# Up and down products of a routed expert layer as plain float32 products, without a split in high and low parts

## What was changed

The tiles of the weights hold float32 and are what the loads write. Each product is one product of float32 operands instead of three of float32r; x is copied once, by VectorE, and h once, by ScalarE. All passes over the weights that made high and low parts are gone, and so are the register values that told TensorE how far the split had to be. The token's share multiplies the result y (128 x 128) instead of h (128 x 512). The shares are taken for four blocks at a time, and the recurrence begins at block 3 instead of 5. The results read back have a tile of their own. The order of the weights' loads is: all of w1 and w3 and a quarter of w2 ahead of the store of the normalised rows, the rest of w2 behind it. The core of the diff (semaphores left out):

```diff
-        HI, LO = 0, 1
-        split = sb("split", [P, 2, 3 * E * F], F32R)
-        raw = split[:, LO, :].bitcast(F32)
+        w13_sb = sb("w13_sb", [P, 2 * E * F])
+        w2_sb = sb("w2_sb", [P, E * F])
...
-        xg_hi = sb("xg_hi", [P, 2, P], F32R)
-        xg_lo = sb("xg_lo", [P, 2, P], F32R)
+        xgT = sb("xgT", [P, 2, P])
+        y_back = sb("y_back", [P, TOP_K, T])
...
-        hT_hi = sb("hT_hi", [P, 2, F], F32R)
-        hT_lo = sb("hT_lo", [P, 2, F], F32R)
+        hT = sb("hT", [P, 2, F])
...
-        y_back_at = [raw[:, k * T:(k + 1) * T].rearrange("p (t d) -> p t d", d=D) for k in range(TOP_K)]
+        y_back_at = [y_back[:, k, :].rearrange("p (t d) -> p t d", d=D) for k in range(TOP_K)]
...
-        xgT_ps, y_ps, h_ps = bank[5][:, 0:P], bank[6][:, 0:2 * P], bank[7][:, 0:S]
+        xgT_ps, y_ps, h_ps = bank[5][:, 0:P], bank[6][:, 0:P], bank[7][:, 0:S]
...
-        y_of = [y_ps] * (NB - 1) + [up_ps[NB % 2][:, 0:2 * P]]
+        y_of = [y_ps] * (NB - 1) + [up_ps[NB % 2][:, 0:P]]
...
-        FIRST = 5
+        FIRST = 3
         def beside(c, phase):
...
+            for m, g in PIECES[2:]:
+                weights_in(m, g)
...
-            for g in (1, 2):
-                for m in SPLIT_ORDER:
-                    weights_in(m, g)
...
-            for m in SPLIT_ORDER:
-                weights_in(m, 3)
+            for g in (1, 2, 3):
+                weights_in(W2, g)
...
-            def low_part(m, g):
-                if g < 3:
-                    pool.wait_ge(hi_by_act, 3 * g + SPLIT_ORDER.index(m) + 1)
-                else:
-                    pool.wait_ge(hi_by_dve, SPLIT_ORDER.index(m) + 1)
-                if m == W3:
-                    pool.wait_ge(w1_lo_ready, g + 1)
-                done = nc.gpsimd.tensor_tensor(split[:, LO, piece(m, g)], raw[:, piece(m, g)],
-                                               split[:, HI, piece(m, g)].bitcast(F32), ALU.subtract)
-                if m == W1:
-                    done.then_inc(w1_lo_ready, 1)
-                else:
-                    done.then_inc(up_split if m == W3 else down_split, 2)
             def gather(b):
...
-            pool.wait_ge(xn_by_dve, 3)
-            for m in SPLIT_ORDER:
-                low_part(m, 0)
-            low_part(W1, 1)
-            low_part(W3, 1)
...
-            low_part(W2, 1)
-            for g in (2, 3):
-                for m in SPLIT_ORDER:
-                    low_part(m, g)
...
-            high_part(W1, 0)
...
-            high_part(W3, 0)
-            high_part(W2, 0)
-            high_part(W1, 1)
-            high_part(W3, 1)
...
-            high_part(W2, 1)
-            for m in SPLIT_ORDER:
-                high_part(m, 2)
             def candidate(r):
...
-            def xg_high(c):
-                need(act, xgT_ps_ready, c)
-                need(act, up_done, c - 2)
-                nc.scalar.activation(xg_hi[:, c % 2, :], xgT_ps, ACT.Copy).then_inc(xg_hi_ready, 1)
             def gate(c):
...
-            def hT_high(c):
+            def turned_h(c):
...
-                nc.scalar.activation(hT_hi[:, c % 2, :], hT_of[c][:, :], ACT.Copy).then_inc(hT_hi_ready, 1)
+                nc.scalar.activation(hT[:, c % 2, :], hT_of[c][:, :], ACT.Copy).then_inc(hT_ready, 1)
             def act_block(c):
-                if 0 < c < NB - 1:
-                    xg_high(c + 1)
...
-                    hT_high(c - 1)
+                    turned_h(c - 1)
...
-            xg_high(0)
-            xg_high(1)
...
-            hT_high(NB - 1)
+            turned_h(NB - 1)
...
-            nc.vector.tensor_copy(expert_no1[:, :], expert_f[:, :]).then_inc(expert_ready, 1)
-            def high_part(m, g):
-                dve.wait_ge(raw_in[m][g], 16)
-                nc.vector.tensor_copy(split[:, HI, piece(m, g)], raw[:, piece(m, g)]).then_inc(hi_by_dve, 1)
...
-            high_part(W1, 3)
...
-            high_part(W3, 3)
-            high_part(W2, 3)
-            def share_of(c):
-                landed(dve, gathered, c)
-                nc.vector.scalar_tensor_tensor(out=slot_share[:, c:c + 1], in0=xg[:, c, D:D + 1],
-                                               scalar=is_first[:, c:c + 1], in1=xg[:, c, D + 1:D + 2],
-                                               op0=ALU.mult, op1=ALU.max).then_inc(slot_share_ready, 1)
             def shares_from(c):
...
-                need(dve, hb_ready, c + count - 1 - AHEAD)
+                need(dve, yb_ready, c + count - 1 - AHEAD)
...
-                dve.wait_ge(slot_share_step, c // LOOP)
+                dve.wait_ge(slot_share_step, c // LOOP + 1)
...
-            def xg_low(c):
-                need(dve, xg_hi_ready, c)
+            def turned_x(c):
+                need(dve, xgT_ps_ready, c)
...
-                nc.vector.tensor_tensor(xg_lo[:, c % 2, :], xgT_ps, xg_hi[:, c % 2, :].bitcast(F32), ALU.subtract
-                                        ).then_inc(xg_lo_ready, 1)
+                nc.vector.tensor_copy(xgT[:, c % 2, :], xgT_ps).then_inc(xgT_ready, 1)
             def gated(c):
...
-                need(dve, slot_share_ready, c)
-                nc.vector.scalar_tensor_tensor(out=hb[:, c % 2, :], in0=silu[:, c % 2, :],
-                                               scalar=slot_share[:, c % AHEAD:c % AHEAD + 1], in1=up_ps[c % 2][:, :],
-                                               op0=ALU.mult, op1=ALU.mult).then_inc(hb_ready, 1)
-            def hT_low(c):
-                need(dve, hT_hi_ready, c)
-                need(dve, y_ps_ready, c - 2)
-                nc.vector.tensor_tensor(hT_lo[:, c % 2, :], hT_of[c][:, :], hT_hi[:, c % 2, :].bitcast(F32), ALU.subtract
-                                        ).then_inc(hT_lo_ready, 1)
+                nc.vector.tensor_tensor(hb[:, c % 2, :], silu[:, c % 2, :], up_ps[c % 2][:, :], ALU.mult
+                                        ).then_inc(hb_ready, 1)
             def result(c):
...
-                nc.vector.tensor_reduce(yb[:, c % AHEAD, :], y_of[c].rearrange("p (n d) -> p d n", n=2), AX.X, ALU.add
-                                        ).then_inc(yb_ready, 1)
+                need(dve, slot_share_ready, c)
+                nc.vector.tensor_scalar(yb[:, c % AHEAD, :], y_of[c], slot_share[:, c % AHEAD:c % AHEAD + 1], None,
+                                        ALU.mult).then_inc(yb_ready, 1)
             def sure(r, n):
...
             def dve_block(c):
...
-                    xg_low(c + 1)
+                    turned_x(c + 1)
...
-                if (c + 1) % LOOP == 0:
-                    shares_from(c + 1)
-                if c > 0:
-                    hT_low(c - 1)
+                if c % LOOP == 1:
+                    shares_from(c - 1)
...
-            share_of(0)
-            xg_low(0)
-            share_of(1)
-            xg_low(1)
-            share_of(2)
-            share_of(3)
+            turned_x(0)
+            turned_x(1)
...
-            hT_low(NB - 1)
...
-            def weights(part, at, width):
-                return split[:, part, bass.ds(at, width)]
             def product(out_ps, j, at):
-                nc.tensor.matmul(out_ps, xg_hi[:, j, :], weights(HI, at, F), start=True, stop=False)
-                nc.tensor.matmul(out_ps, xg_hi[:, j, :], weights(LO, at, F), start=False, stop=False)
-                return nc.tensor.matmul(out_ps, xg_lo[:, j, :], weights(HI, at, F), start=False, stop=True)
+                return nc.tensor.matmul(out_ps, xgT[:, j, :], w13_sb[:, bass.ds(at, F)], start=True, stop=True)
             def turn_x(c):
...
-                need(pe, xg_lo_ready, c - 1)
+                need(pe, xgT_ready, c - 1)
...
-            def split_done(what, c):
-                if c in last_expert:
-                    pe.wait_ge(what, last_expert[c])
-                elif c == ALL_SPLIT:
-                    pe.wait_ge(what, E)
             def up(c, at):
...
-                split_done(up_split, c)
-                need(pe, xg_lo_ready, c)
+                if c == 0:
+                    pe.wait_ge(w13_in, 16 * len(PIECES))
+                need(pe, xgT_ready, c)
...
-                    need(pe, hT_lo_ready, c - 1)
+                    need(pe, hT_ready, c - 1)
...
             def down(c, at):
...
-                split_done(down_split, c)
-                need(pe, hT_lo_ready, c)
+                if c == 0:
+                    pe.wait_ge(w2_in, 16 * (E // 2))
+                need(pe, hT_ready, c)
...
-                    rows = slice(f * P, (f + 1) * P)
-                    w_at = at + (W2 * E * F + f * D)
-                    nc.tensor.matmul(y_of[c].rearrange("p (n d) -> p n d", n=2), hT_hi[:, j, rows],
-                                     split[:, :, bass.ds(w_at, D)], start=(f == 0), stop=False)
-                    last = nc.tensor.matmul(y_of[c][:, P:2 * P], hT_lo[:, j, rows], weights(HI, w_at, D),
-                                            start=False, stop=(f == FC - 1))
```

(41 more changed lines are left out.)

## The program it belongs to

```
# x: tokens x 128 (normalised), gate_w: 128 x 8, w1, w3: 8 x 128 x 512, w2: 8 x 512 x 128
logits = x @ gate_w
probs = softmax(logits)
expert_weights, expert_indices = top_k(probs, 2)
expert_weights = expert_weights / expert_weights.sum(-1, keepdims=True)
for i in range(8):
    wi = where(expert_indices == i, expert_weights, 0.0).sum(-1)
    h = silu(x @ w1[i]) * (x @ w3[i])
    out = out + (h @ w2[i]) * wi[..., None]
```

## Baseline

| | |
|---|---|
| time before, median of 3 (lowest to highest) | 177.28 us (177.26 to 178.39) |
| the profiled execution: its own time, its span | 177.13 us, 175.3 us |
| busy: TensorE, VectorE, GpSimd, ScalarE | 82%, 76%, 61%, 56% |
| chain of waits: TensorE, VectorE, DMA, issue | 75%, 7%, 7%, 6% |
| granted clock, 16 to 40 us, 40 to 60, 60 to 163 | 0.74, 0.89, 1.00 |

### Its profile

The page is one execution under the profiler, slowest core; times in us unless marked ns, Lnnn a source line. Parts: engine busy times, 40 slices in busy tenths (PEclk is TensorE's granted clock), DMA queues, the critical chain, the costliest instruction groups (busy, mean ns, idle before and its releaser), DMA issues.

```text
span 175.3 us, 3547 instructions
## 1 busy us (share of the span) xinstructions
PE 144.5 (82%) x956; PEld 125.0 (71%) x956; DVE 133.8 (76%) x336; ACT 98.0 (56%) x188; POOL 107.5 (61%) x113
## 2 busy tenths in 40 slices
PE   2968999348994999999999999999999999983000
PEld 2747789326783878888888889898989898972000
DVE  1983689703679798998999989999899899972083
ACT  6089499922552647666676576666765767440000
POOL 5019960477999987777777777777777533335000
PEclk9999579855999999999999999999999999999655
DMA  5999679112100011211111111111233100001596
GB/s 147 315 337 347 173 235 346 39 46 60 31 4 0 4 30 44 66 46 57 53 45 60 49 51 58 49 53 53 45 56 56 45 34 15 30 17 49 183 337 198
DMA packets 14946, 16.93 MB, mean 97 GB/s; under 512 B 2289, under 2 KB 10481, under 8 KB 14801
## 3 DMA queue, kind: packets, MB, share of 16 engines
q1 hardware_dynamic: 11856, 10.51, 19.4%
q0 software_dynamic: 2496, 5.16, 10.8%
q10 hardware_dynamic: 576, 1.05, 1.6%
HBM read 12.04 MB, written 4.67 MB: 95 GB/s over the span
## 4 chain that ended last, share of the span: by engine, by line
PE 75%; DVE 7%; DMA 7%; issue 6%; SPq 1%; ACT 1%; POOL 1%; POOLq 0%; DVEq 0%
PE bank L980 13%; PE bank L931 11%; PE bank L933 10%; PE bank L932 10%; PE bank L966 9%; PE bank L856 6%; PE bank L982 5%; DMA split<-y_rows 3%; PE bank L939 3%; DMA xs<-in_L_attn_x_t_dram 3%; PE bank L868 3%; DVE xn L846 2%; PE bank L915 2%; PE bank L874 1%; DMA y_rows<-yb,index 1%
## 5 line engine op out<-in xcount | busy, mean ns | idle before, releaser
L399 POOL DMA_INDIRECT y_rows<-yb,index x39 | 38.8, 995 | 23.5 <-DVE yb L762 15.3
L393 POOL DMA_INDIRECT xg<-xn_rows,index x39 | 37.8, 969 | 19.2 <-issue 10.7
L980 PE MATMUL bank<-split,hT_hi 128*128 x156 | 41.0, 341 | 0.6 <-DVE yb L762 0.6
L526 ACT ACTIVATE hT_hi<-bank 128x512 fp32r<-128x512 f32 x39 | 23.3, 598 | 22.7 <-PE bank L966 22.7
L931 PE MATMUL bank<-split,xg_hi 128*128 x78 | 35.1, 450 | 0.0
L982 PE MATMUL bank<-split,hT_lo 128*128 x156 | 34.9, 224 | 0.0
L747 DVE SCALAR_TENSOR_TENSOR hb<-silu,slot_share,bank 128x512 f32<-128x512 f32 x39 | 29.0, 743 | 6.8 <-PE bank L933 5.0
L932 PE MATMUL bank<-split,xg_hi 128*128 x78 | 31.5, 403 | 0.0
L933 PE MATMUL bank<-split,xg_lo 128*128 x78 | 31.4, 403 | 0.0
L520 ACT ACTIVATE silu<-bank 128x512 f32<-128x512 f32 x39 | 23.3, 596 | 14.2 <-PE bank L933 14.0
L755 DVE TENSOR_TENSOR hT_lo<-bank,hT_hi 128x512 fp32r<-128x512 f32 x39 | 26.9, 690 | 5.1 <-ACT hT_hi L526 3.9
(11 more groups left out here) (116 smaller groups left out, 187.5 us busy)
## 6 DMA issues: line engine op xcount, KB each, us to landing
split<-in_L_ffn_w_dram SPq DMA_DIRECT2D x12, 512.0 KB, 7.0
xn_rows<-xn SPq DMA_DIRECT2D x1, 1040.0 KB, 5.2
xs<-in_L_attn_x_t_dram SPq DMA_DIRECT2D x4, 256.0 KB, 3.7
split<-y_rows SPq DMA_DIRECT2D x4, 256.0 KB, 5.8
split<-y_rows ACTq DMA_DIRECT2D x4, 256.0 KB, 6.2
out_dram<-xn SPq DMA_DIRECT2D x4, 256.0 KB, 2.6
xg<-xn_rows,index POOLq DMA_INDIRECT x39, 2.6
y_rows<-yb,index POOLq DMA_INDIRECT x39, 2.3
```

The lines of the kernel that those rows point to most:

```text
L393: nc.gpsimd.indirect_dma_start(xg[:, j, :], None, xn_rows, bass.IndirectOffsetOnAxis(ap=index[:, b, 0:1], axis=0)).then_inc(gathered[j], 16)
L399: nc.gpsimd.indirect_dma_start(y_rows, bass.IndirectOffsetOnAxis(ap=index[:, b, 1:2], axis=0), yb[:, b % AHEAD, :], None).then_inc(scatter ...
L980: nc.tensor.matmul(y_of[c].rearrange("p (n d) -> p n d", n=2), hT_hi[:, j, rows], split[:, :, bass.ds(w_at, D)], start=(f == 0), stop=False)
```

## A guess before measuring

The prediction took TensorE to bound the kernel throughout, so a block's cost there counts. 177.3 + 16.4 for longer blocks - 8.1 for four gains = 185.6; it predicted 185.5 us, range 180 to 193, slower with chance 0.87.

## Timing with the edit

Change in run time: +2.5%.

The change made the kernel slower: 182.22 us (median of 4 runs, 181.64 to 185.35) against 177.83 us for the kernel before, a ratio of 1.0247 with a 95% interval of 1.018 to 1.032. The ratio leaves out one execution of each kernel (180.04 us before, 185.35 us after) that fell in a slower state, which comes with either kernel. The profiled execution took 182.47 us, with a span of 180.6 us.

A forecast was written before the change was run, and what follows sets the result against it.

The forecast's parts named there:

- TensorE bounds the kernel from the first block to the last: Whole run: late blocks follow each other after 2.84 us, with no wait between instructions, at full clock.
- A float32 up product takes 0.88 us, 0.44 us a record: Up products on TensorE: 512 columns cost about 0.44 us a record, 0.88 a product, 1.76 a block, against 1.40 before.
- A block takes 0.42 us more, 39 of them 16.4 us: TensorE's blocks: each takes about 3.26 us, 0.42 more than before, so 39 blocks add 16.4 us.
- The down products stay eight records of about 0.12 us: Down products of each block: still eight records of about 0.12 us, 0.94 us together, against about 0.88 before.
- The start comes 3.4 us earlier, as register loads held TensorE: Before the blocks: TensorE's 4.92 us wait ends late through register loads; x turned at 39.06, gather landed by 35.5; gain 3.4.
- Some of the half-clock stretch goes, 1.0 us: Start of the blocks: with a shorter TensorE idle time some half-clock running may go, gaining 1.0 us.
- TensorE's stall behind VectorE goes, 3 us: Without splitting on GpSimd, VectorE operations on four elements (2.21 us) shrink and TensorE's stall behind them goes, about 3 us.
- The tail gains 0.7 us: End of the kernel: the low part of h is gone, gaining 0.7 us.

## Afterwards

### Why the prediction was right, and where its sizes were off

The main cause of the slowdown is the float32 up product. TensorE has next to no wait between blocks (0.2 us of idle time ahead of all 312 records of the down products, none ahead of the up products), so the kernel pays in full for what a block costs there. Two up products cost 1.72 us a block as float32 and 1.40 us as six float32r products; the block period went from 2.84 to 3.16 us, and 39 blocks make 12.3 us. The rest of the change gave 7.0 us of that back. With nothing but this product changed, the kernel before took 188.4 us in one run instead of 177.5; with it alone taken back (the low part of the weights left out), the period of the kernel after returned to 2.83 us and its time fell from 182.2 to 173.6 us, though that kernel started 3.8 us late through its own copies.

- **TensorE bounds the kernel from the first block to the last.** Right, but for one wait of 2.6 us in the kernel before, which the prediction priced. Its busy share is the only one that rose, to 86%, and with the columns of the up and down products halved (half of their results left out) the time fell to 150.1 us.
- **A float32 up product takes 0.88 us, 0.44 us a record.** Close: 0.86 and 0.43. The 0.44 us was the author's estimate, and no row of the kernel before and no run shows where it comes from. What the runs showed in its place: 156 records for the 78 products, two for each; 512 columns take 0.43 us a record and 256 take 0.215. A float32 record of 512 columns thus costs 1.85 times a float32r one of as many (0.233 us). At 0.233 us a record a product would have taken 0.47 us, and the two of a block 0.93 instead of the 1.40 before.
- **A block takes 0.42 us more, 39 of them 16.4 us.** This is the mis-sized term: it was 0.32 and 12.3 us. Of the 0.10 us too much, 0.04 were on the up products (0.44 us was put on a record, 0.43 measured), 0.05 on the down products (0.94 us, 0.89 measured) and 0.01 on the turn of x.
- **The down products stay eight records of about 0.12 us.** Right in the number; a record takes 0.11 us, and the eight took 0.89 us against 0.87 before. With 64 columns a record takes 0.105 us and with 128 it takes 0.111, so columns are not what it is paid by. What it is paid by is not shown: no run changed anything of it but its columns. The load of its weights has a record of its own in the profile, 0.19 us long on average, and these overlap, as 312 of them are 59.9 us and the group is busy for 37.8.
- **The start comes 3.4 us earlier, as register loads held TensorE.** The cause was right: with the seven loads put back in the kernel after, a wait of 4.93 us returned and the first up product moved from 37.91 to 40.51 us. The size was 2.6 us instead of 3.4 (the two times that the prediction names for it are in fact 3.6 us apart): the first up product stands behind the turn of the second block's x, so that without the loads TensorE waits for the second gather (landed at 37.44 us), and the routing ahead of it ended 0.6 us later in the profiled execution (32.88 against 32.27). No run explains the 0.6 us; in three other profiled executions the routing ended at 32.2, 32.6 and 33.7 us.
- **Some of the half-clock stretch goes, 1.0 us.** Mostly wrong. TensorE still idles between 34.1 and 37.5 us, but for one turn of x; its granted clock was 1.00 from 32 to 36 us and 0.70 from 36 to 40. The first four up records take 3.38 us where later ones take 1.72; the granted clock was 0.50 from 38 to 41 us and 1.00 from 41 on. The excess over full clock is about 1.7 us against about 1.9 before, so only 0.2 to 0.3 us came back. The 1.0 us was the author's estimate, and no run shows what the length of the stretch hangs on.
- **TensorE's stall behind VectorE goes, 3 us.** Right, and caused by GpSimd's passes over the weights. With the late ones all but left out, the kernel before took 173.9 us instead of 177.5 (ratio 0.979, 0.966 to 0.992), its blocks 110.8 us instead of 114.2, and the two four-element operations took 0.15 and 0.17 us instead of 1.65 and 2.21. Both stretched operations read two tensors in SBUF and ended within 0.1 us of the end of a GpSimd pass, while the low part of h, which has one input in PSUM, took its usual 0.69 us in the same stretch (0.68 at 54.86 us). Why the passes drew them out no run shows.
- **The tail gains 0.7 us.** Right in sum: 0.4 us up to the last down product and 0.3 us behind it, of which the latter can be chance.

The gains together were 7.0 us (12.3 less the 5.3 by which the span grew) against 8.1 forecast. The cost was 4 us too high and the gains 1 us, so the two errors partly cancelled, by luck, and the time came out 3 us below the forecast.

### What to carry to other kernels

Price a change of TensorE's operand type by what one block costs in the chain of waits, with the columns of the product: a float32 product of 512 columns cost 0.86 us and three float32r products 0.70, while with 128 columns the two were equal (0.22 us each, four of them 0.89 and 0.87 us). For the float32 one a run shows that columns are not the bound (0.105 us a record with half of them, against 0.111); for the float32r ones no run varied them, but at the rate of a record of 512 columns (0.233 us) their 384 columns would take only 0.17 us, by the author's estimate. Splitting in high and low parts has a price outside the products. Of the 7.0 us that the rest of the change gave back, about half (3.4 us of the profiled spans) was passes on GpSimd that drew out tiny VectorE operations (1.65 and 2.21 us instead of 0.15 and 0.17), and 2.6 us was register loads that served the split. With the passes all but left out the kernel before took 173.9 us, so the price of a product and the price of what prepares its operands are best timed apart.

### What the runs showed of the hardware that was not expected

- A float32 record of TensorE with 512 columns cost 0.43 us and a float32r one 0.233, a factor of 1.85. So one float32 product of two records cost 3.7 times a float32r record (0.86 us), and three float32r products 3.0 times (0.70).
- Seven single register loads on TensorE add about 4.7 us to the wait ahead of its next product (4.93 us of idle time against 0.21), some 0.7 us each. The six registers that one instruction loads ahead of them cost no more than the 0.21 us that remain when the seven are gone.
- Two VectorE operations on four elements a partition took 1.65 and 2.21 us beside GpSimd passes of 2.4 us each, ten times their usual 0.16 us and more. In the profile this is busy time and not idle time: each of the two was drawn out to the end of a pass (52.63 us beside 52.60, 54.94 beside 54.92). GpSimd's issue of a scatter, 1.01 us long, did not do it: beside that they took 0.15 and 0.17 us.
